# A mixer stage whose scan result stays token-major until it is gated, with an instruction order of its own for each engine

## The diff under test

`zsT` becomes token-major `zs`; GpSimd adds the three parts (`join`); VectorE gates the sum in SBUF; ScalarE squares with an accumulated sum; TensorE only turns the gated tile, and ScalarE copies it out of PSUM. Each engine has an order of its own in `MIXER_AT`, and a place past 420 falls into the next iteration. Both counts of unread matmuls are 0. Some steps are cut in two (`shift_dt`/`mean_bc`, `angles`/`decays`, `rotate`/`rotate_low`, `decays`/`sine`, and `states` into single halves). There is one more iteration of the loop, which only finishes what was put late. `clear_semaphores` clears the same semaphores in ranges.

```diff
-MIXER_AT = {"wo": 1, "out": 3, ... one list of 83 slots, followed by every engine
+MIXER_AT = {
+    "DVE": {"out": 150, "stats_gate": 170, "gate": 340, "top": 380, "variants": (10, 60, 110, 210),
+        "states": (30, 50, 140, 160, 260, 280, 370), "products": (120, 220, 350, 420),
+        "gated": (200, 330, 460, 500), "mean_read": 520, "experts": (20, 70, 180, 240), "low": 400,
+        "y": 310, "stats": 320, "shift": 90, "mean_bc": 130, "steps": 190, "decays": 230, "angles": 250,
+        "weights": 270, "rotate": 290, "rotate_low": 300, "diagonal": 360, "mask": 390},
+    "ACT": {"xn_gate": 190, "turn_gate": 220, "own": (60, 130, 240, 280), "squares": (180, 270, 500, 520),
+        "evac_y": (420, 460, 510, 540), "experts": (20, 150, 170, 210), "xn": 260, "turn": 290,
+        "project": (10, 30, 50, 70), "gates": 140, "square_bc": 110, "soft": 160, "decays": 200,
+        "sin": 230, "bt": 250},
+    "POOL": {"own": (10, 30, 130, 140), "join": (40, 100, 150, 420), "experts": (50, 80),
+        "stats_gate": 60, "rms": 440, "stats": 120, "norm_bc": 70, "rotate": 90, "diagonal": 110},
+    "PE": {"wo": 130, "turn_gate": 210, "gate": 250, "chunks": (50, 140, 220, 310),
+        "rest": (100, 180, 290, 320), "turn_y": (330, 440, 490, 530),
+        "experts": (0, 10, 80, 150, 160, 170, 190, 240), "busy": (230, 260), "sumT": 270, "turn": 340,
+        "project": (30, 40, 60, 90), "gates": 120, "sums": 200, "bt": 280, "scores": 300},
+}
+MIXER_SLOTS = 420
+UNREAD = (0, 0)
...
-        ITERATIONS = BATCH + 3
+        ITERATIONS = BATCH + 4
...
+        def placed(engine, i, q):
+            def pieces(name, role):
+                at = AT[engine][name]
+                for late in (1, 0):
+                    for k, place in enumerate(at if isinstance(at, tuple) else (at,)):
+                        if place == q + SLOTS * late and batches(i - late)[role] is not None:
+                            yield batches(i - late)[role], k
+            return pieces
...
 # VectorE, gated
-                    dve.wait_ge(S["yT"], upto("yT", b, t + 1))
+                    dve.wait_ge(S["sum"], upto("sum", b, t + 1))
...
-                    v.tensor_tensor(yzT[:, t], ps[:, 5, 0:256].rearrange("p (c m) -> p c m", c=2),
-                                    zsT[:, b % 2, :, P * t:P * t + P], ALU.mult).then_inc(S["yz"], 1)
+                    v.tensor_tensor(yz[:, t % 2, :], own[:, t % 2, 0], zs[:, b % 2, t, :], ALU.mult).then_inc(S["yz"], 1)
...
 # ScalarE
-                    a.activation(sqy[:, t % 2], yzT[:, t], ACT.Square).then_inc(S["sqy"], 1)
+                    a.activation(sqy[:, t % 2], yz[:, t % 2, :], ACT.Square, accum_out=ms[:, t:t + 1]).then_inc(S["sqy"], 1)
+
+                def evacuate_y(b, t):
+                    act.wait_ge(S["yT"], upto("yT", b, t + 1))
+                    a.copy(yzT[:, t].rearrange("p c m -> p (c m)"), ps[:, 5, 0:256]).then_inc(S["yzT"], 1)
...
 # GpSimd
+                def join(b, t):
+                    pool.wait_ge(S["own_w"], upto("own_w", b, t + 1))
+                    pool.wait_ge(S["prod"], upto("prod", b, t + 1))
+                    wait(g.tensor_tensor(own[:, t % 2, 0], own[:, t % 2, 0], pt[:, t % 2, 0], ALU.add))
+                    g.tensor_tensor(own[:, t % 2, 0], own[:, t % 2, 0], pt[:, t % 2, 1], ALU.add).then_inc(S["sum"], 1)
...
 # TensorE
-                    for c in range(2):
-                        three_products(ps[:, 3 + c, :], lambda h: w["w_in_hl"][:, h, 512 + P * c:512 + P * c + P],
-                                       lambda l: xhl[:, l, :]).then_inc(S["pr_z"], 1)
+                    for t in range(NT):
+                        ins = three_products(ps[:, 3 + t // 2, D_INNER * (t % 2):D_INNER * (t % 2) + D_INNER],
+                                             lambda h: xhl[:, h, P * t:P * t + P], lambda l: w["w_in_hl"][:, l, 512:768])
+                        if t % 2:
+                            ins.then_inc(S["pr_z"], 1)
...
-                    if t == 2:
-                        keep_busy(5)
...
                 def turn_y(b, t):
-                    pe.wait_ge(S["prod"], upto("prod", b, t + 1))
-                    pe.wait_ge(S["own_w"], upto("own_w", b, t + 1))
+                    pe.wait_ge(S["yz"], upto("yz", b, t + 1))
                     if t or b:
-                        pe.wait_ge(S["yz"], upto("yz", b, t))
+                        pe.wait_ge(S["yzT"], upto("yzT", b, t))
...
                     for c in range(2):
-                        for k, part in enumerate((own[:, t % 2, 0], pt[:, t % 2, 0], pt[:, t % 2, 1])):
-                            ins = mm(ps[:, 5, P * c:P * c + P], part[:, P * c:P * c + P], w["ident"][:, :],
-                                     start=k == 0, stop=k == 2)
+                        ins = nc.tensor.transpose(ps[:, 5, P * c:P * c + P], yz[:, t % 2, P * c:P * c + P], w["ident"][:, :])
                     ins.then_inc(S["yT"], 1)
-
-                def mean_square(b, t):
-                    pe.wait_ge(S["sqy"], upto("sqy", b, t + 1))
-                    for c in range(2):
-                        ins = mm(ps[:, 5, 256 + 2 * t:258 + 2 * t], sqy[:, t % 2, c, :], ones[:, :],
-                                 start=c == 0, stop=c == 1, skip_group_check=True)
-                    ins.then_inc(S["ms_mm"], 1)
```

More of the change, by code:

```diff
@@ L32, with clear_semaphores @@
 ATT_SCALE = float((64 / 16) ** -0.5)
+def clear_semaphores(nc, nums):
+    first = nums[0]
+    for n, after in zip(nums, nums[1:] + [None]):
+        if after != n + 1:
+            nc.gpsimd.sem_clear(range(first, n + 1))
+            first = after
 def rope_tables():
@@ L963 @@
 MIXER_AT = {
[L965 to L969, removed]
@@ L970 @@
-    "low2": 82, "project": (1, 2, 3, 6), "gates": 11, "shift": 7, "soft": 15, "steps": 34, "norm_bc": 15, "sums": 41,
-    "angles": 49, "weights": 56, "rotate": 65, "diagonal": 74, "diagonal_p": 71, "bt": 73, "scores": 75, "mask": 78,
-}
+    "DVE": {
+        "out": 150,
+        "stats_gate": 170,
+        "gate": 340,
+        "top": 380,
+        "variants": (10, 60, 110, 210),
+        "states": (30, 50, 140, 160, 260, 280, 370),
+        "products": (120, 220, 350, 420),
+        "gated": (200, 330, 460, 500),
+        "mean_read": 520,
+        "experts": (20, 70, 180, 240),
+        "low": 400,
+        "y": 310,
+        "stats": 320,
+        "shift": 90,
+        "mean_bc": 130,
+        "steps": 190,
+        "decays": 230,
+        "angles": 250,
+        "weights": 270,
+        "rotate": 290,
+        "rotate_low": 300,
+        "diagonal": 360,
+        "mask": 390,
+    },
@@ new lines @@
+    "ACT": {
+        "xn_gate": 190,
+        "turn_gate": 220,
+        "own": (60, 130, 240, 280),
+        "squares": (180, 270, 500, 520),
+        "evac_y": (420, 460, 510, 540),
+        "experts": (20, 150, 170, 210),
+        "xn": 260,
+        "turn": 290,
+        "project": (10, 30, 50, 70),
+        "gates": 140,
+        "square_bc": 110,
+        "soft": 160,
+        "decays": 200,
+        "sin": 230,
+        "bt": 250,
+    },
+    "POOL": {
+        "own": (10, 30, 130, 140),
+        "join": (40, 100, 150, 420),
+        "experts": (50, 80),
+        "stats_gate": 60,
+        "rms": 440,
+        "stats": 120,
+        "norm_bc": 70,
+        "rotate": 90,
+        "diagonal": 110,
+    },
@@ new lines @@
+    "PE": {
+        "wo": 130,
+        "turn_gate": 210,
+        "gate": 250,
+        "chunks": (50, 140, 220, 310),
+        "rest": (100, 180, 290, 320),
+        "turn_y": (330, 440, 490, 530),
+        "experts": (0, 10, 80, 150, 160, 170, 190, 240),
+        "busy": (230, 260),
+        "sumT": 270,
+        "turn": 340,
+        "project": (30, 40, 60, 90),
+        "gates": 120,
+        "sums": 200,
+        "bt": 280,
+        "scores": 300,
+    },
+}
+MIXER_SLOTS = 420
+UNREAD = (0, 0)
@@ new lines, in _ @@
+                        for b, _ in at("top", TAIL):
+                            dve.wait_ge(S["gate_read"], all_of("gate_read", b))
+                            top_two(v, dve, S["dve"], mark, gl, g8, gix, gif)
+                            count_choices(v, dve, S["dve"], mark, gif, onehot, w, cnt_acc)
+                        for b, t in at("variants", SCAN):
+                            variants(b, t)
+                        for b, k in at("states", SCAN):
+                            states(b, k)
@@ new lines, in _ @@
+                        for b, t in at("products", SCAN):
+                            products(b, t)
+                        for b, t in at("gated", SCAN):
+                            gated(b, t)
+                        for b, _ in at("mean_read", SCAN):
+                            mean_square(b)
+                        for b, k in at("experts", FFN):
+                            expert(b, 2 * k)
+                        for b, _ in at("low", FFN):
+                            dve.wait_ge(S["xh"], all_of("xh", b))
```

(114 more changed lines are left out.)

312 lines of the change are left out of this document (94 added, 218 removed).

## The computation

```python
proj = x @ W_in                      # z (256) | x_raw (2x256) | B (2x64) | C (64) | dt | lam | theta
x_raw = silu(x_raw); Bm = _rms(Bm) * B_norm_bias; Cm = _rms(Cm) * C_norm_bias
dt = clip(softplus(dt_raw + dt_bias), 1e-4, 0.5); lam = sigmoid(lam_raw)
Cr, Br = _rope(Cm, cos, sin), _rope(Bm, cos, sin)
# chunked scan over 128 tokens with a state of 64 per head:
y = y_intra + y_inter                # 32 heads x 8 = 256 columns per token
y = _rms(y * silu(z))
return y @ W_out
```

## The kernel as it stood

| | kernel before |
|---|---|
| median of 3 runs | 2500.99 us |
| lowest, highest | 2490.32, 2504.65 us |
| the profiled execution, its time | 2492.45 us |
| its span, mean granted TensorE clock | 2490.3 us, 0.963 |
| PE, DVE, ACT, POOL busy over the span | 86%, 73%, 57%, 58% |

### Profiler output for the unedited kernel

How to read it: one execution, slowest core, us unless ns; L and a number is a source line. 1 busy time by engine, 2 the same in 40 slices (tenths; PEclk the granted TensorE clock), 3 DMA queues, 4 the chain that set the end, 5 groups by cost and what they waited for, 6 DMA issues and landing times. The chain is left out here.

```text
span 2490.3 us, 39953 instructions
## 1 busy us (share of the span) xinstructions
PE 2152.8 (86%) x14226; PEld 986.3 (40%) x14226; DVE 1827.8 (73%) x4240; ACT 1408.9 (57%) x2651; POOL 1448.4 (58%) x1264
## 2 busy tenths in 40 slices
PE   3689889989989989989999998479899898998778
PEld 1223233333333333333333322246566566665534
DVE  5777777777777777777777772368888888887668
ACT  2166666566566566566567566254655555556234
POOL 3366666665675665675665645146556565656358
PEclk9699999999999999999999999699999999999789
DMA  3221121212112112112112110100000000000033
GB/s 118 55 49 39 35 52 43 50 37 52 43 35 64 31 35 65 31 35 64 31 45 50 43 57 9 34 14 22 27 23 26 23 27 22 23 18 18 10 103 109
DMA packets 86599, 103.70 MB, mean 42 GB/s; under 512 B 10241, under 2 KB 68737, under 8 KB 86273
## 3 DMA queue, kind: packets, MB, share of 16 engines
q1 hardware_dynamic: 86400, 101.16, 15.5%
HBM read 29.55 MB, written 20.97 MB: 20 GB/s over the span
## 5 line engine op out<-in xcount | busy, mean ns | idle before, releaser
L386 DVE TENSOR_REDUCE mS<-ps 128x1 f32<-128x512 f32 x1024 | 672.1, 683 | 248.9 <-PE ps L758 243.5
L545 ACT ACTIVATE pr<-ps 128x512 f32<-128x512 f32 x1024 | 586.1, 598 | 382.3 <-PE ps L742 365.7
L615 POOL TENSOR_TENSOR prs<-pr 128x512 f32<-128x512 f32 x384 | 487.1, 1289 | 226.2 <-ACT pr L545 226.2
L758 PE MATMUL ps<-kst,qst 96*128 96x512 f16 x1024 | 393.1, 392 | 64.5 <-DVE mS L386 55.7
L742 PE MATMUL ps<-qst,kst 97*128 97x512 f16 x1024 | 388.7, 387 | 37.1 <-ACT pr L545 35.5
L780 PE MATMUL ps<-pr,vt 128*32 128x512 f32 x2048 | 279.2, 618 | 0.0
L742 PEld LDWEIGHTS ps<-qst,kst 97*128 97x128 f16 x1024 | 97.8, 98 | 372.5 <-ACT pr L545 229.8
L619 POOL TENSOR_TENSOR terms<-terms 128x512 f32<-128x512 f32 x128 | 162.7, 1271 | 99.9 <-DVE terms L379 99.9
L624 POOL TENSOR_TENSOR lo<-terms,hi 128x512 f16<-128x512 f32 x128 | 147.8, 1155 | 81.8 <-ACT hi L525 81.8
L379 DVE TENSOR_TENSOR terms<-ps,shared 128x512 f32<-128x512 f32 x256 | 172.1, 679 | 26.1 <-POOL lo L624 19.8
L758 PEld LDWEIGHTS ps<-kst,qst 96*128 96x128 f16 x1024 | 100.7, 98 | 222.1 <-DVE mS L386 156.2
(11 more groups left out here) (267 smaller groups left out, 4386.6 us busy)
## 6 DMA issues: line engine op xcount, KB each, us to landing
qst<-hi SPq DMA_DIRECT2D x128, 128.0 KB, 2.4
kst<-hi SPq DMA_DIRECT2D x128, 128.0 KB, 2.4
qst<-lo SPq DMA_DIRECT2D x64, 128.0 KB, 2.4
kst<-lo SPq DMA_DIRECT2D x64, 128.0 KB, 2.4
x<-in_q SPq DMA_DIRECT2D x16, 256.0 KB, 3.0
shared<-in_rope SPq DMA_DIRECT2D x1, 4096.0 KB, 14.1
x<-yold SPq DMA_DIRECT2D x16, 256.0 KB, 3.0
n<-kept SPq DMA_DIRECT2D x16, 256.0 KB, 2.1
```

The source lines that it names most:

```text
L386: v.tensor_reduce(mS[:, b % 2, t, s:s + 1], ps[:, 2 + n % 2, :], AX, ALU.max).then_inc(S["s_read"], 1)
L545: a.activation(pr[:, s % 2, g, :], ps[:, g % 2, :], ACT.Exp, scale=ATT_SCALE).then_inc(S["exp"], 1)
L615: g.tensor_tensor(prs[:, c, :], pr[:, 0, c, :], pr[:, 1, c, :], ALU.add).then_inc(S["prs"], 1)
L758: mm(ps[:, 2 + n % 2, :], qst[0:3 * DH, h, P * t:P * t + P], kst[0:3 * DH, h, :], start=True, stop=True).then_inc(S["s"], 1)
```

## Measured

Faster: a run takes 2.9% less time than it did.

The changed kernel takes 2424.47 us (median of 4 runs, 2421.98 to 2428.02) against 2498.41 us for the kernel before on the same chips: a ratio of 0.9707, 95% interval 0.9674 to 0.9739, so 74 us or 2.9% faster.

The account below looks back on a forecast made before the run. TensorE was taken to bound the mixer stage before, VectorE and GpSimd after: 37.5 + 4 = 41.5 us a batch. Saving 4 us a batch, 64 us over sixteen, gives 2501 - 64 = 2437 us, 8 times in 10 between 2375 and 2505.

Parts of the forecast that it names:

- TensorE sets the pace before: Mixer stage, kernel before: TensorE, busy 40.9 us of each 45.5 us batch, sets the batch time, against 37.5 for VectorE.
- TensorE's work falls to 32 us: Mixer stage: the change takes a net 11.1 us a batch from TensorE, counted as 9 for overlap, leaving about 32 us.
- The turn's price: Mixer stage, TensorE: the eight transposes put back cost 1.3 us a batch.
- VectorE at 37.5 us and some idle time becomes the limit: Mixer stage after the change: VectorE keeps 37.5 us of work, plus 4 us idle, so a batch takes 41.5 us.
- GpSimd at 37.0 us is a second limit: Mixer stage: eight additions at 1262 ns add 10.1 us a batch, bringing GpSimd to 37.0 us, a limit beside VectorE.
- The clock falls to 0.66 and the kernel to 2570 us: Mixer stage: TensorE's 32 us become 48, a batch about 50 us; slower by over 0.5% for any reason had chance 0.14.
- The 4 us of idle time for VectorE: Mixer stage: the limiting engine idled 4.5 us a batch before; with separate orders it was given 4 us again.

## Looking back

### Why the prediction was right, and where its reasons were not

The forecast was 2437 us, in a range of 2375 to 2505 us, faster with a chance of 0.79. Measured were 2424.5 us. The main cause of the gain: VectorE stood idle for 8.0 us in each batch, 6.6 us of it waiting for other engines, and now stands idle for 2.0 us, while its work stayed nearly the same (37.5 and 38.3 us). So a batch takes 40.3 us in place of 45.5 us. What took these waits away, the new data path or the new orders, no run divides.

- **"TensorE sets the pace before": only partly true.** It was the busiest engine, 40.9 of 45.5 us. But with the turn cut to one of three parts its work fell by 3.6 us a batch and the batch by only 0.95 us (2479.4 against 2495.6 us). With the seven unread matmuls left out, 1.8 us of work, the kernel before got slower, 2517.7 against 2496.8 us. The engines stood in a ring of mutual waits: VectorE waited for TensorE's products, gate and mean squares, TensorE for VectorE's states and ScalarE's copies. Work taken away from TensorE mostly made its pauses longer: from 4.6 to 7.2 us in the first of these two kernels.
- **"TensorE's work falls to 32 us": 34.9 us.** The turn's price was near (1.7 us for eight transposes, forecast 1.3). Most of the rest is the experts' sum: its matmuls took 384 ns in place of 275 for two thirds of them, 2.0 us a batch in all. They stand right behind a wait of 2.6 us, and the stage's mean granted clock is 0.94 instead of 1.00; that the clock is the reason fits, but wasn't tested by itself.
- **"VectorE at 37.5 us and some idle time becomes the limit": right in the main, and the step that carried the forecast.** Four spare additions made VectorE's busy time 1.0 us longer (they took 2.6 us themselves, while others got shorter) and the batch 1.1 us. Its work in the changed kernel is 38.3 us, 0.8 more than counted, and its idle time 2.0 us where I allowed 4; the two errors partly cancel, and 41.5 us was forecast for 40.3. It isn't the only thing that counts: with the unread matmuls put back on TensorE the batch took 0.7 us more, and with 0.86 us of VectorE's work given to other engines only 0.2 us less (2420.6 us).
- **"GpSimd at 37.0 us is a second limit": no.** Its work is 32.5 us. The eight additions of the join took 836 and 1168 ns in place of 1262, 8.1 us a batch and not 10.1, and GpSimd's other work fell by 2.5 us (its addition of the own term from 1262 to 927 ns, that of the experts from 2025 to 1315 ns). With the second addition of the join left out the batch fell by 0.74 us, not through a wait but because VectorE's own work fell from 38.3 to 37.2 us.
- **"The clock falls to 0.66 and the kernel to 2570 us": it didn't come.** The stage ran at 0.94. With the unread matmuls put back into the changed kernel the clock was 0.97 and the batch 0.7 us longer, so they are of no use there. In the kernel before they were: without them it took 0.85% longer.
- **What the forecast didn't price: the places of the steps. Here it had luck.** The 4 us of idle time for VectorE were taken over from TensorE's idle time before, with no reason why the new places should give that. The old kernel with the new path alone, placed by hand, took 2683 us, and after moving turns, gates and squares 2595 us. The new orders with the old path took 2718 us and, placed again, 2544 us. All are slower than the kernel before, and VectorE stood idle in them for 10.7 to 25.3 us a batch. Moving places alone changed a batch by 5.9 and 12.6 us. Of VectorE's waits before, those for the turned tile and the mean square (1.7 us a batch) were for results that the new path no longer takes from TensorE. Those for the scan's products, the gate and the rotation (4.1 us a batch) were for results that the same engine makes in both kernels; they went because that engine came to them earlier or VectorE asked later. How the gain divides between path and orders stays open: hand-placed versions of one part don't show what the best places would give.

### What to carry to other kernels

An engine that is 90% busy need not be the limit: take some of its work away in a trial and see how much of it the period gives back; here it was a quarter (0.95 of 3.6 us). Where you add work instead, read from the trace what the added instructions took and what the others did: four additions priced at 1.1 us took 2.6 us here, and the engine's busy time grew by 1.0 us. When a pipeline follows fixed orders, a change of data path has to be judged together with the places of its steps: one hand-placed trial of the same path lost 186 us, the next 101 us, and the changed kernel gains 74 us. Filler matmuls are worth testing again after every such change: here they were worth 0.85% before and nothing after (0.25% longer with them, within the intervals).

### What the runs showed of the hardware

**VectorE and GpSimd lengthen each other, by instruction.** The changed kernel's timeline, first VectorE, then GpSimd (start us, us, engine, line):

```profile
1925.02 0.28 DVE L1298 TENSOR_TENSOR m_kept<-m_state,m_wh 128x128 f32<-128x128 f32 x1
...
1926.77 1.07 DVE L1298 TENSOR_TENSOR m_kept<-m_state,m_wh 128x128 f32<-128x128 f32 x1
...
1931.50 0.70 DVE L1267 COPY m_br<-m_br 128x256 f32<-128x256 f32 x1
```

```profile
1926.39 2.39 POOL L1602 TENSOR_TENSOR m_rp<-m_bcn,m_sc 128x384 f32<-128x384 f32 x2
...
1931.13 0.92 POOL L1631 TENSOR_TENSOR m_own<-m_own,m_pt 128x256 f32<-128x256 f32 x1
```

The same 128x128 product took 0.28 us with little beside it and 1.07 us when it started 0.38 us into GpSimd's multiplications. The extra 0.79 us is about the time that the first of GpSimd's two multiplications still had to run (they take 2.39 us together; an estimate from these rows). The copy took 0.70 us; with GpSimd's second addition left out, all sixteen copies took 293 to 296 ns. Not every neighbour does it: of the 67 such products in the window 1700 to 2150 us, 16 took over 0.4 us, all started while a GpSimd instruction ran, but 23 others started so too and stayed at 0.28 to 0.30 us. The same work so costs more or less by where it falls in time, and relieving VectorE of 0.86 us a batch brought 0.2 us: six small products of each batch took 515 ns in place of 453, and a wait for TensorE grew. In the Trainium skill, the page GPSIMD Engine Reference (Specifications) says that GpSimd's SBUF interfaces are shared with VectorE, with contention for VectorE's instructions in a two-port mode or with two SBUF inputs. The trace agrees for three that grew from before to after (two SBUF inputs: 286 to 453 ns, 282 to 719 ns, 558 to 994 ns) and for VectorE's product of a PSUM tile, which stayed at 687 and 681 ns. Two that also varied have one SBUF input: a TENSOR_SCALAR of 128x256 (293 and 614 ns) and the copy (294 and 699 ns); whether they ran in a two-port mode no trace here shows. Not all grew: a subtraction with two SBUF inputs fell from 1244 to 967 ns.

**TensorE's clock falls inside a batch.** Stretches of 5 us in the changed kernel:

```profile
1920.00:1925.00 5.00, 2.91 (x34) 1.96 (x32) 4.43 (x13) 3.59 (x9) 3.30 (x2) 1.00 0.00 0
1925.00:1930.00 5.00, 4.37 (x25) 4.31 (x26) 4.89 (x9) 1.58 (x4) 4.76 (x4) 0.70 0.35 110
1930.00:1935.00 5.00, 3.98 (x47) 2.87 (x48) 4.82 (x16) 1.07 (x2) 3.83 (x6) 0.96 0.17 52
```

TensorE was busy 2.91 of 5 us, then the granted clock was 0.70 for 5 us, a mixture of the levels 0.50 (1.2 GHz) and 1.00 (2.4 GHz). It was nearly back in the next stretch. What such dips cost no run shows by itself: the old kernel without its unread matmuls had a clock of 0.97 in place of 1.00 and took 0.9 us a batch more, and the changed kernel with them had 0.97 in place of 0.94 and took 0.7 us more.
